# A graph network's layer boundary: half 0 of 1024 nodes is normalised, added and multiplied into eight banks before half 1 has its variance

### What is the reference?

```python
h = input_feature
for l in range(5):
    xl = h @ W[l] + b[l]                       # the table of rows that the edges gather
    ee = edge_attr @ We[l] + be[l]
    msg = norm * jax.nn.relu(xl[row] + ee)
    agg = jnp.zeros_like(xl).at[col].add(msg)
    conv = agg + jax.nn.relu(xl + root[l]) / deg[:, None]
    mean = conv.mean(axis=0)
    var = conv.var(axis=0)
    hbn = (conv - mean) * jax.lax.rsqrt(var + BN_EPS) * gamma[l] + beta[l]
    if l < 4:
        hbn = jax.nn.relu(hbn)
    h = hbn + h
```

### What does the change do?

Blocks 0 and 1 (1024 nodes, eight tiles) are split by halves. ScalarE normalises half 0 of both blocks as soon as that half has its scale, before it squares half 1; half 1 of the two blocks follows when its scale is there, and then blocks 2 to 6 whole. VectorE and GpSimd add each half of these blocks by itself. TensorE multiplies half 0 of eight tiles into eight banks, then half 1 of the eight; the remaining tiles go as before, with eight banks in turn instead of four. Behind the last layer normalisation and addition are split in the same way, and the transposes are left as they are.

```diff
+        NORMS = UG + 2
+
+        def normed(l, j, half=None):
+
+            if j < 2:
+                return (l - 1) * NORMS + (2 if half != 0 else 0) + j + 1
+            return (l - 1) * NORMS + 2 + j + 1
+
+        def wait_group(eng, l, j, half=None):
+
+            done, each = (h_dve, -(-UG // 2) + 1) if j % 2 == 0 else (h_pool, UG // 2 + 1)
+            eng.wait_ge(done, (l - 1) * each + (1 if half == 0 else j // 2 + 2))
...
                     else:
+                        pool.wait_ge(bn_norm, normed(l, 1, 0))
+                        nc.gpsimd.tensor_tensor(hT[:, 0, ucols(1)], hT[:, 0, ucols(1)], hb[1][:, 0, :],
+                                                ALU.add).then_inc(h_pool, 1)
                         for j in range(UG):
-                            pool.wait_ge(bn_norm, (l - 1) * UG + j + 1)
-                            if j % 2:
+                            pool.wait_ge(bn_norm, normed(l, j))
+                            if j == 1:
+                                nc.gpsimd.tensor_tensor(hT[:, 1, ucols(1)], hT[:, 1, ucols(1)], hb[1][:, 1, :],
+                                                        ALU.add).then_inc(h_pool, 1)
+                            elif j % 2:
                                 h = hT[:, :, ucols(j)]
...
-                    for t in range(TT if l else 0):
-                        if t % 4 == 0:
-                            wait_group(pe, l, t // 4)
-                        pe.wait_ge(t_row, reuse(l * TT + t))
+                    def table_half(t, a):
+                        return nc.tensor.matmul(ps[t % BANKS][:, 0:D], hT[:, a, tcols(t)], W_all[:, HALVES * l + a, :],
+                                                start=(a == 0), stop=(a == HALVES - 1))
+
+                    if l > 0:
                         for a in range(HALVES):
...
+                            for t in range(BANKS):
+                                if t % 4 == 0:
+                                    wait_group(pe, l, t // 4, a)
+                                last = table_half(t, a)
+                                if a:
+                                    last.then_inc(t_mm, 1)
+                        for t in range(BANKS, TT):
+                            if t % 4 == 0:
+                                wait_group(pe, l, t // 4)
+                            pe.wait_ge(t_row, of(l * TT + t - BANKS))
+                            table_half(t, 0)
+                            table_half(t, 1).then_inc(t_mm, 1)
...
+                def normal_part(l, j, halves_of):
+                    for a in halves_of:
+                        last = nc.scalar.activation(hb[j % 3][:, a, 0:ulen(j)], acc[:, a, ucols(j)],
+                                                    ACT.Relu if l < L else ACT.Identity,
+                                                    scale=small[:, 4 * a + 2:4 * a + 3], bias=small[:, 4 * a + 3:4 * a + 4])
+                    last.then_inc(bn_norm, 1)
...
                     for a in range(HALVES):
...
-                    act.wait_ge(bn_scale, HALVES * (l + 1))
-
-                affine(act, L, wait_group)
+                        spread_of(l, a)
+                        act.wait_ge(bn_scale, HALVES * l + a + 1)
+                        for j in range(2):
+                            normal_part(l + 1, j, [a])
+                    for j in range(2, UG):
+                        if j >= 3:
+                            wait_group(act, l + 1, j - 3)
+                        normal_part(l + 1, j, range(HALVES))
+
...
+                def raise_h(l, j, to, half=None):
+                    dve.wait_ge(bn_norm, normed(l, j, half))
+                    part = slice(0, HALVES) if half is None else slice(half, half + 1)
+                    h = to[:, part, ucols(j)]
+                    nc.vector.tensor_tensor(h, h, hb[j % 3][:, part, 0:ulen(j)], ALU.add).then_inc(h_dve, 1)
...
                         nc.vector.scalar_tensor_tensor(shift, nmean, scale, prm[:, b_:b_ + 1], ALU.mult,
                                                        ALU.add).then_inc(bn_scale, 1)
-
-                dve.wait_ge(x1_sum, KT)
+                        raise_h(l + 1, 0, hT if l < L - 1 else x1T, a)
```

More of the change, by code:

```diff
@@ L1088, in _ @@
                 for j in range(1, UG, 2):
-                    pool.wait_ge(bn_norm, (L - 1) * UG + j + 1)
-                    h = x1T[:, :, ucols(j)]
-                    nc.gpsimd.tensor_tensor(h, h, hb[j % 3][:, :, 0:ulen(j)], ALU.add).then_inc(h_pool, 1)
+                    if j == 1:
+                        pool.wait_ge(bn_norm, normed(L, j, 0))
+                        nc.gpsimd.tensor_tensor(x1T[:, 0, ucols(1)], x1T[:, 0, ucols(1)], hb[1][:, 0, :],
+                                                ALU.add).then_inc(h_pool, 1)
+                    pool.wait_ge(bn_norm, normed(L, j))
+                    part = slice(1 if j == 1 else 0, HALVES)
+                    h = x1T[:, part, ucols(j)]
+                    nc.gpsimd.tensor_tensor(h, h, hb[j % 3][:, part, 0:ulen(j)], ALU.add).then_inc(h_pool, 1)
             @block.tensor
@@ L1133, in _ @@
                 for l in range(L):
-                    for t in range(TT if l else 0):
-                        if t % 4 == 0:
-                            wait_group(pe, l, t // 4)
-                        pe.wait_ge(t_row, reuse(l * TT + t))
+                    def table_half(t, a):
+                        return nc.tensor.matmul(ps[t % BANKS][:, 0:D], hT[:, a, tcols(t)], W_all[:, HALVES * l + a, :],
+                                                start=(a == 0), stop=(a == HALVES - 1))
+                    if l > 0:
                         for a in range(HALVES):
-                            last = nc.tensor.matmul(ps[t % RING][:, 0:D], hT[:, a, t * P:t * P + P],
-                                                    W_all[:, HALVES * l + a, :], start=(a == 0), stop=(a == HALVES - 1))
-                        last.then_inc(t_mm, 1)
+                            for t in range(BANKS):
[10 more added lines that the diff above has]
+                            table_half(t, 1).then_inc(t_mm, 1)
                     def edge_term(k, c):
@@ L1209, in _, with spread_of @@
                     nc.scalar.copy(dinv_b[:, cols], ps[6 + g % 2][:, 0:cols.stop - cols.start]).then_inc(bc_copy, 1)
+                def normal_part(l, j, halves_of):
[4 more added lines that the diff above has]
+                    last.then_inc(bn_norm, 1)
+                def spread_of(l, a):
+                    act.wait_ge(bn_mean, HALVES * l + a + 1)
+                    nc.scalar.activation(junk, acc[:, a, 0:N], ACT.Square, bias=small[:, 4 * a:4 * a + 1],
+                                         accum_out=mv[:, a, 0:1]).then_inc(bn_square, 1)
+                    act.wait_ge(bn_square, HALVES * l + a + 1)
+                    nc.scalar.activation(mv[:, a, 1:2], mv[:, a, 0:1], ACT.Sqrt, scale=1.0 / N,
+                                         bias=eps[:]).then_inc(bn_sd, 1)
                 for l in range(L):
-                    if l > 0:
-                        affine(act, l, wait_group)
                     def message(k, c):
@@ L1269, in rows @@
                     dve.wait_ge(rows_moved[t % SLOTS], slot_stores(l, t % SLOTS) + 16 * (t // SLOTS))
-                    nc.vector.tensor_tensor(t_rows[:, t % SLOTS, :], ps[t % RING if l else RING + t % RING][:, 0:D],
+                    nc.vector.tensor_tensor(t_rows[:, t % SLOTS, :], ps[t % BANKS if l else RING + t % RING][:, 0:D],
                                             b_all[:, l, :], ALU.add).then_inc(t_row, 1)
@@ L1309, in _ @@
                 for l in range(L):
-                    if l > 0:
-                        raise_h(l, 0, hT)
                     for t in range(TT if l else 0):
@@ L1371, in _ @@
                     dve.wait_ge(c_acc, of((l + 1) * NT - 1, 2))
+                    if l == L - 1:
+                        dve.wait_ge(x1_sum, KT)
                     for a in range(HALVES):
@@ L1405, in shifts @@
                                                    ALU.mult).then_inc(f_rs, 1)
-                raise_h(L, 0, x1T)
                 raise_h(L, 2, x1T)
```

### Where does the old version spend its time?

One profiled execution on the slowest core, in us unless ns is written; L12 is line 12 of the kernel. 1 busy time (PEld: TensorE's weight loads), 2 busy tenths in 40 slices (PEclk: granted clock), 3 DMA queues, 4 the chain that ended last, 5 costly groups with the idle time before them and its releaser, 6 DMA issues.

```text
span 3923.7 us, 100225 instructions
## 1 busy us (share of the span) xinstructions
PE 3301.7 (84%) x22476; PEld 2756.9 (70%) x22476; DVE 2912.9 (74%) x8927; ACT 1687.2 (43%) x3970; POOL 2758.3 (70%) x3050
## 2 busy tenths in 40 slices
PE   7999985999888888788888788887788887888885
PEld 6999984999776666566666566665666665666663
DVE  4656667888777777677777677777677777778876
ACT  1434442555544444344444344444344444344444
POOL 4777773777677777577777577776677776677774
PEclk8989996999999999899999899999999999999997
DMA  6989993999655555355555355554455554555553
GB/s 209 311 288 314 311 305 112 326 332 329 203 154 156 158 155 155 112 158 158 156 158 156 117 156 159 158 155 142 133 158 156 158 157 122 152 157 156 157 158 94
DMA packets 396161, 722.12 MB, mean 184 GB/s; under 512 B 69279, under 2 KB 208546, under 8 KB 395951
## 3 DMA queue, kind: packets, MB, share of 16 engines
q0 software_dynamic: 120992, 330.73, 29.6%
q1 hardware_dynamic: 244303, 307.91, 25.2%
q10 hardware_dynamic: 30784, 82.59, 5.5%
HBM read 612.90 MB, written 108.07 MB: 184 GB/s over the span
## 4 chain that ended last, share of the span: by engine, by line
DMA 25%; POOL 13%; issue 11%; DVE 11%; PE 9%; DVEq 4%; ACT 2%; ACTq 0%; POOLq 0%
DMA xg<-gcn_table,src_idx 24%; POOL xg L1083 13%; DVE ring_a L1330 5%; PE ps L1156 3%; PE ps L1139 2%; DVE sums_den L1347 2%; DVEq L204 2%; PE ps L1147 2%; DVE S L1321 1%; DVE sums_den L1373 1%; PE ps L1167 1%; ACT ring_b L1218 1%; PE ps L1118 0%; DVEq L1321 0%; DVEq L1347 0%
## 5 line engine op out<-in xcount | busy, mean ns | idle before, releaser
L1083 POOL DMA_INDIRECT xg<-gcn_table,src_idx x2080 | 1975.9, 950 | 700.3 <-issue 440.1
L1156 PEld LDWEIGHTS ps<-S,ring_b 128*128 128x128 f32 x8320 | 1151.1, 192 | 899.7 <-ACT ring_b L1218 546.1
L1218 ACT ACTIVATE ring_b<-ring_a,dinv_src 128x256 f32<-128x256 f32 x2080 | 1056.3, 508 | 1591.9 <-DVE ring_a L1330 1591.1
L1156 PE MATMUL ps<-S,ring_b 128*128 128x128 f32 x8320 | 1389.1, 290 | 410.6 <-ACT ring_b L1218 319.3
L1147 PE MATMUL ps<-conv,attr_in 128*128 128x256 f32 x4160 | 1252.5, 384 | 2.1 <-DVE bwd_max L1270 2.1
L1330 DVE TENSOR_TENSOR ring_a<-ps,xg 128x256 f32<-128x256 f32 x2080 | 875.3, 421 | 297.5 <-DMA xg<-gcn_table,src_idx 270.3
L1347 DVE TENSOR_TENSOR sums_den<-sums_den,ps 128x256 f32 x2080 | 860.3, 414 | 183.2 <-PE ps L1156 171.6
L1321 DVE TENSOR_SCALAR S<-iota_f,dst_rel 128x128 f32<-128x128 f32 x2080 | 636.8, 306 | 13.3 <-ACT sums_den L1209 6.7
L1147 PEld LDWEIGHTS ps<-conv,attr_in 128*128 128x128 f32 x4160 | 637.3, 193 | 4.4 <-DVE bwd_max L1270 3.7
L818 POOL TENSOR_TENSOR xg<-xg,ex_rows 128x256 f32<-128x256 f32 x416 | 243.0, 616 | 134.4 <-DMA xg<-x_l_stash 118.5
L566 PE MATMUL ps<-conv,sums_den 128*128 128x128 f32 x1664 | 319.1, 288 | 0.0
(11 more groups left out here) (211 smaller groups left out, 2988.9 us busy)
## 6 DMA issues: line engine op xcount, KB each, us to landing
attr_in<-attr_T SPq DMA_DIRECT2D x520, 256.0 KB
sums_den<-xr_table SPq DMA_DIRECT2D x416, 128.0 KB
xg<-x_l_stash SPq DMA_DIRECT2D x104, 512.0 KB, 5.5
xg<-gcn_table,src_idx POOLq DMA_INDIRECT x2080
x_l_stash<-xg ACTq DMA_DIRECT2D x52, 512.0 KB
x_l_stash<-sums_den ACTq DMA_DIRECT2D x52, 512.0 KB
attr_T<-attr_out ACTq DMA_DIRECT2D x104, 256.0 KB, 5.0
attr_in<-in_edge_attr SPq DMA_DIRECT2D x78, 256.0 KB, 5.5
```

The lines of the kernel that those rows point to most:

```text
L1083: pool.indirect_dma_start(xgd[:, c, :] if l else xg[:, c, :], None, gcn_table if l else gcn0_table, bass.IndirectOffsetOnAxis(ap=src_idx[: ...
L1156: last = nc.tensor.matmul(o[:, a * P:a * P + P], ring_b[:, c % RING, a * P:a * P + P], S[:, c % RING, :], start=True, stop=True)
L1218: nc.scalar.activation(ring_b[:, c % RING, :], ring_a[:, c % RING, :], ACT.Relu, scale=dinv_src[:, ds(k * NC + c, 1)]).then_inc(c_msg, 1)
```

### How fast was the old version?

| | |
|---|---|
| time, median of 3 runs | 3925.35 us (3924.29 to 3926.26) |
| profiled execution, time and span | 3925.5 us, 3923.7 us |
| PE busy | 3301.7 us (84%) |
| DVE busy | 2912.9 us (74%) |
| POOL busy | 2758.3 us (70%) |
| ACT busy | 1687.2 us (43%) |
| mean granted TensorE clock | 0.958 |

### What did the forecast say?

Between layers TensorE was taken to bound the kernel: 4.4 us gained a boundary, 17.6 in four, less 0.7 behind the last layer, gives 16.9 us and a forecast of 3908.5 us, between 3903 and 3915.

### Did it help?

Run time stayed within half a per cent, down by 0.47%.

The kernel with the change takes 3905.09 us (median of five runs, 3903.65 to 3911.66), the kernel before 3925.35 us in the same comparison. The ratio is 0.9953 with a 95% interval of 0.9942 to 0.9964, that is 18.4 us less (14.1 to 22.8); the two medians differ by 20.3 us. The profiled execution of the changed kernel is the longest of its five, 3911.66 us with a span of 3909.6 us; so the spans of the two traces differ by 14.1 us only, and the stretches have to be compared one by one.

What follows compares the result with a forecast made beforehand.

Steps and rivals of the forecast that it cites:

- TensorE would start 4.7 us earlier at each boundary: Between layers: half 0 is normalised before half 1's square, so TensorE starts the table's products 4.7 us earlier.
- Half 1 would come later: At each boundary: half 1's first add ends at 1618.8; eight half tiles take 4.0 us; TensorE waits at most 1.4.
- the slow first products: After TensorE's idle stretch: first products slower than the mean would shorten the wait of at most 1.4 us.
- a late block 2: At each boundary: block 2 is added until 1622.5, about when tile 8 needs it; a few tenths of wait.
- the tail would move by 0.7 us: Behind the last layer: block 0 is complete 0.7 us later than the transposes' 3887.85, and the tail moves by that.
- The way it could have ended slower: Table's 25 tiles a third longer at lower pace: each boundary loses 8.2 us against 4.7 gained, 3940 us; slower 0.04.

### Why was the prediction right?

The kernel took 3905.09 us where 3908.5 was forecast (3903 to 3915): 18.4 us less than before by the ratio (14.1 to 22.8), where 16.9 was forecast. The main cause is the one that was named: between two layers the next layer's gathers wait for the whole table, and TensorE makes the table without a pause once it has its first features; with half 0 normalised ahead of half 1's square it starts 9.27 us after VectorE's first batch-norm pass instead of 13.99. From that pass to the next layer's first gather the four boundaries took 164.7 us and take 146.9 us, 17.9 us less.

Point by point:

- **TensorE would start 4.7 us earlier at each boundary.** It does, by 4.72. With both squares taken ahead of any normalisation, and the split by halves and the eight banks kept, it starts at 11.96 us, and of 17.9 us 7.7 are left (3917.75 us, 0.9981 of the time before). So 2.0 of the 4.7 us come from the split alone: one pass of 0.81 us and an add of 0.69 us stand before the first product instead of 1.52 and 1.23, and the first pass needn't wait for half 1's scale. The other 2.7 are that half 0 doesn't wait for half 1's variance.
- **Half 1 would come later, with its first add done 14.6 us after the first pass, but TensorE would have eight half tiles to do until then.** Half 1's first add ended at 14.62 us, and TensorE showed no wait between its first and last product. But it was close, and only the clock made it so: TensorE started at 1.2 GHz for about 5 us, and had its eight half tiles done at about 15.2 us (12 of their 16 instructions in the first 5.0 us, the rest at the full clock's 0.22 us each). With 22 products of no use put into TensorE's idle time the table began at 2.4 GHz, the eight half tiles took 3.7 us, and TensorE then stood 1.69 us for half 1 at three of the four boundaries, 1.33 us at the other. The forecast had named the slow first products as what would shorten the wait, but gave no size for it.
- **The eight half tiles are needed.** With four banks, and so four half tiles ahead of half 1 and four banks for the rest of the table, TensorE started just as early and then waited 1.6 to 2.0 us for half 1 and 0.3 to 0.6 us for VectorE's bias adds. The products took 28.1 us instead of 24.3, and the kernel 3922.52 us: nearly all of the gain was gone. The wait for half 1 is about half of this loss. The rest came behind it: VectorE's add of block 4 came later, beside an add of GpSimd's, and took 2.9 to 3.1 us instead of 1.5; TensorE's last 52 instructions stood behind it and began 25.9 us after the first pass at every boundary. At two of the four boundaries the clock, which had come up to 2.4 GHz, also fell to 1.2 GHz about 1 us behind the wait. What that cost isn't shown, and neither is what four half tiles would cost if all eight banks served the rest.
- **0.3 us of the 4.7 would be lost to a late block 2.** The size was right (4.47 us a boundary are left), the reason wrong, so the match is luck. Block 2's add was expected to take 2.07 us as before and to end with TensorE waiting; it took 1.22 us and nobody waited for it. Even at 2.07 us it would have ended about 0.5 us before TensorE, at its measured pace, came to tile 8 (estimated from 12 instructions in 5.0 us and 20 at 0.22 us). The 0.28 us went to TensorE's products, 24.33 us on average instead of 24.05, with no wait in them. The granted clock accounts for it: of the products, 5.9, 4.2, 3.6 and 3.9 us were at 1.2 GHz at the four boundaries before, and 5.0, 5.3, 4.8 and 5.1 us after, 0.65 us more on average, and at half the pace that costs 0.3 us. Why the clock came up later isn't shown; with both squares first the products took between 23.27 and 24.51 us at the boundaries of one execution.
- **Behind the last layer the tail would move by 0.7 us.** The first transposes did move, from 14.06 to 14.69 us after the first pass. The end moved by 0.2 us only, from 49.91 to 50.11: VectorE's next work, the moments, began at 20.69 instead of 20.48 us, since its adds of blocks 2 and 4 took 1.23 and 1.89 us instead of 1.90 and 2.20. This term was over-sized by 0.5 us.
- **The way it could have ended slower**, a start that keeps TensorE at its lower pace, did not come: 24.3 us for the products against 24.05. With four banks the danger was real in kind: at two of four boundaries the lower clock came back behind the wait.

The two traces differ by 14.1 us, not by the 17.7 us that the four boundaries and the tail give. The other 3.6 us lie elsewhere: 1.6 ahead of the first boundary and 2.0 in the four stretches from a layer's first gather to the next batch norm (526.2 us each on average before, 526.7 after). The 1.6 are no effect of the change as far as the traces tell: in six of them the first boundary's first pass began between 1602.8 and 1607.6 us, at 1604.2 before. For the 2.0 this is open: the four stretches sum to 2104.9 us in the one trace of the kernel before, and to between 2106.0 and 2107.1 us in the five traces with the split.

### What carries over to other kernels?

If an engine waits for a reduction over all of the data, look for the part of its work that needs only a part of the reduction, and give it enough of that part to cover the rest: here eight accumulators, opened with the first half of the contraction and closed with the second, cover the second half's variance, and four don't. Time such a change from the last event that both kernels share (here the first batch-norm pass), since a whole run moves by several us where nothing was changed: the five times of the changed kernel span 8 us. Count what stands behind the cover too: with four banks about half of the loss arose behind the wait that the cover was for, where a late add of VectorE's held up the rest of the table. And when the cover is just long enough, know what makes it so: here a TensorE at 2.4 GHz from the start exposes the wait again.

### What did the runs show of the hardware?

VectorE's add of one block (128x1024, both inputs in SBUF) took 2.07 us before and 1.22 us after. Before, it began at 1619.73, while GpSimd's add of block 1 ran (1618.36 to 1620.71), and it ended 1.09 us after that; with the change GpSimd's add ended 0.09 us into it. With both squares first, the two adds overlapped again:

```profile
1616.92 1.27 POOL L1072 TENSOR_TENSOR hT<-hT,attr_out 128x512 f32<-128x512 f32 x1
...
1617.57 1.70 DVE L1295 TENSOR_TENSOR hT<-hT,stage 128x1024 f32<-128x1024 f32 x1 [0.96 <-ACT stage L1229]
```

VectorE's add again ended 1.08 us after GpSimd's, so nearly all of its time lies behind GpSimd's add: it stood still while GpSimd added. GpSimd's memset, which ran during VectorE's 1.22 us add at 1621.81 in the changed kernel, cost it nothing: behind the last layer such an add took 1.23 us with GpSimd idle. The Trainium skill, SBUF — State Buffer, section "Who interferes with whom", says that a VectorE instruction with two SBUF inputs contends with a GpSimd instruction that reads SBUF and not with one that only writes it; the traces agree, with 1.70 and 2.07 us beside the adds and 1.22 us beside the memset.

TensorE's granted clock follows what the engine did with a delay. The table began at 1.2 GHz behind idle stretches of 9.9 and 14.6 us, and at 2.4 GHz behind one of 0.37 us. With four banks, at the first boundary, the clock was 1.00 all through the 1.90 us wait for half 1 and fell 1.1 us after it, while TensorE was busy again. With 22 products of no use a wait of 1.69 us, behind 13.4 us of products at 2.4 GHz, brought no fall; with 18, an idle stretch of 2.09 us, behind 7.9 us of products at 2.4 GHz, did. In these cases the fall showed in the work behind the wait, not in the wait. What it cost with four banks can't be read from TensorE's busy time: that was 25.6 us a table at the first boundary and more, 25.9 and 26.1, at the two where the clock had not come up before the wait, against 24.3 with the change.
